# Input in bordered row pairs, two rounds written out, and a gated unit with 512-column taps

**Profile.** One profiled execution on the slowest core, in us unless ns is written; L12 is line 12 of the kernel. 1 busy time (PEld: TensorE's weight loads), 2 busy tenths in 40 slices (PEclk: granted clock), 3 DMA queues, 4 the chain that ended last, 5 costly groups with the idle time before them and its releaser, 6 DMA issues. The chain is left out here.

```text
span 15065.9 us, 198791 instructions
## 1 busy us (share of the span) xinstructions
PE 13251.9 (88%) x70654; PEld 7860.9 (52%) x70654; DVE 9261.9 (61%) x11249; ACT 6445.9 (43%) x8311; POOL 4476.5 (30%) x2460
## 2 busy tenths in 40 slices
PE   3989999799989979979997999899987888778887
PEld 2544555577754535545554777654453555235552
DVE  2545555466656645445554666566527999689993
ACT  1324555211122223335553111222246888578884
POOL 1320000233322223300001333222203777157770
PEclk9989999999999989979999999999999999999999
DMA  5432222344333324422222444333231000210005
GB/s 146 137 103 75 76 76 67 108 139 134 127 103 100 94 70 135 136 61 75 72 75 86 137 132 133 114 96 100 87 132 60 22 25 22 73 41 25 22 19 178
DMA packets 888842, 1360.92 MB, mean 90 GB/s; under 512 B 80368, under 2 KB 780336, under 8 KB 790192
## 3 DMA queue, kind: packets, MB, share of 16 engines
q1 hardware_dynamic: 888496, 1356.00, 29.4%
HBM read 834.49 MB, written 554.96 MB: 92 GB/s over the span
## 5 line engine op out<-in xcount | busy, mean ns | idle before, releaser
L1197 DVE TENSOR_REDUCE a_mx<-ps_p 128x8 f32<-128x512 f32 x2048 | 1320.5, 687 | 1323.4 <-PE ps_p L1092 1323.2
L1312 PE MATMUL ps_x<-x_xd,lepm 128*128 128x256 f32 x9216 | 2119.3, 379 | 0.0
L1312 PEld LDWEIGHTS ps_x<-x_xd,lepm 128*128 128x128 f32 x9216 | 1746.0, 189 | 267.1
L1161 ACT ACTIVATE a_pr<-ps_k 128x1024 f32<-128x1024 f32 x1024 | 1049.9, 1025 | 835.0 <-PE ps_k L1111 834.9
L1353 ACT COPY x_middle<-ps_x 128x512 f32<-128x512 f32 x256 | 150.0, 586 | 2414.3 <-PE ps_x L1312 2414.3
L1092 PE MATMUL ps_p<-a_kb,a_q 64*128 64x256 f32 x8192 | 1079.7, 383 | 87.0 <-issue 69.0
L1111 PE MATMUL ps_k<-a_qm,a_kb 64*128 64x512 f32 x4096 | 1136.7, 632 | 12.5 <-ACT a_pr L1161 12.5
L1092 PEld LDWEIGHTS ps_p<-a_kb,a_q 64*128 64x128 f32 x8192 | 795.8, 190 | 639.3 <-DVE a_mx L1197 311.2
L1374 DVE SCALAR_TENSOR_TENSOR x_partial<-x_middle,attb 128x256 f32<-128x256 f32 x256 | 188.7, 737 | 1211.2 <-ACT x_middle L1353 1211.2
L534 DVE RECIPROCAL x_sd<-x_sd 128x512 f32<-128x512 f32 x256 | 856.4, 3345 | 44.3 <-ACT x_sd L542 44.3
L2379 DVE RECIPROCAL den<-den 128x512 f32<-128x512 f32 x256 | 855.0, 3340 | 3.0 <-ACT den L2306 3.0
(11 more groups left out here) (379 smaller groups left out, 28905.5 us busy)
## 6 DMA issues: line engine op xcount, KB each, us to landing
xs<-IMG SPq DMA_DIRECT2D x192, 1024.0 KB, 4.9
AO<-a_ao SPq DMA_DIRECT2D x128, 1024.0 KB, 7.0
x_xs<-XH SPq DMA_DIRECT2D x64, 1280.0 KB
g_xs<-XH SPq DMA_DIRECT2D x64, 1280.0 KB
p_xs<-IMG SPq DMA_DIRECT2D x128, 576.0 KB
X<-p_x SPq DMA_DIRECT2D x64, 1024.0 KB
XH<-p_xh SPq DMA_DIRECT2D x64, 1024.0 KB, 3.9
a_xs<-XH SPq DMA_DIRECT2D x64, 1024.0 KB, 11.0
```

Of the source, the lines that this page charges most:

```text
L1161: nc.scalar.activation(pr[:, h, pair, :, :], pk[:, :, :], ACT.Exp).then_inc(S["probs_ready"], 1)
L1197: ins = nc.vector.reduce_max(mx[:, i % 2, 2 * g:2 * g + 2, 4 * k:4 * k + 4, 8], pp[:, k, :, :].rearrange("p t (h k) -> p t h k", h=4), AX.X)
L1312: mm = nc.tensor.matmul(px[:, k % 2, a, :], lepm[:, g, q, :], source(g), start=(a in (1, 2) and g == 0 and q == pair[0][0]), stop=(g == 2 ...
```

**Timings so far.**

| what | before |
|---|---|
| time, median of 3 runs (lowest to highest) | 15103.97 us (15077.61 to 15121.13) |
| profiled execution, its own time / its span | 15067.65 us / 15065.9 us |
| TensorE, VectorE, ScalarE, GpSimd busy, share of the span | 88%, 61%, 43%, 30% |
| gated unit, round 2, 9800 to 10880 us: VectorE gate product of 512 columns (L1526), mean | 678 ns |
| the same: VectorE sum of two SBUF tiles, 256 columns (L1510), mean; longest pair shown from 10301.34 us on | 680 ns; 2.55 us |
| the same: VectorE sum of SBUF and PSUM, 256 columns (L1519), mean | 413 ns |
| the same: GpSimd's four input sums per image and strip (L567 to L570), means | 2340, 2332, 2332, 2521 ns |
| the same: ScalarE Gelu of 512 columns (L1499), mean | 722 ns |

**Task.**

```python
for i in range(D):                                       # D = 2 rounds
    x = x + _conv(x, pos_w[i], pos_b[i], 1, groups=x.shape[1])
    y = x.transpose(0, 2, 3, 1)
    y = y + _attn(_ln(y, ...), ...)                      # windows, top-4 routing, 5x5 lepe
    y = y + _glu(_ln(y, ...), fc1_w[i], ..., fc2_b[i])
    x = y.transpose(0, 3, 1, 2)

def _glu(y, fc1_w, fc1_b, pw_w, dw_w, dw_b, fc2_w, fc2_b):
    t = y @ fc1_w + fc1_b
    xh, vh = jnp.split(t, 2, -1)                         # 128 channels each
    xh = _conv(xh.transpose(0, 3, 1, 2), pw_w, None, 0)  # 1x1
    xh = _conv(xh, dw_w, dw_b, 1, groups=dw_w.shape[0])  # depthwise 3x3
    xh = jax.nn.gelu(xh, approximate=False) * vh.transpose(0, 3, 1, 2)
    return xh.transpose(0, 2, 3, 1) @ fc2_w + fc2_b
```

**Patch.** Three things change. The host lays the input out in row pairs with a zero row above and below, the kernel reads it as `IMG[0]`, and the DMA copy and the border writes of `IMG[0]` are gone. The kernel-level loop over the two rounds becomes two written-out copies. In the gated unit the step is a quad of four row pairs: each tap is 512 columns wide in one of two PSUM tiles (`pa` for taps 1 and 0, `pb` for 2 and 3), the values and the projection of the quad before are placed between the taps in two halves, only tap 1 is copied out of PSUM, and VectorE reads taps 2, 0 and 3 from PSUM. `in_quads` is the helper that the positional stage uses already: `at(0)` is the current quad and `at(1)` the one before; `past(q, of, k)` is the count at which a semaphore with `of` steps per quad has done step k of quad q.

```diff
+def row_pairs(x):
+
+    pairs = x.reshape(N, C, RP, 2, W).transpose(0, 3, 1, 2, 4).reshape(N, P, RP, W)
+    return np.ascontiguousarray(np.pad(pairs, ((0, 0), (0, 0), (1, 1), (0, 0))))
...
-    IMG = dram("IMG", [D + 1, N, P, RP + 2, W])
+    IMG = [I["x"]] + [dram(f"IMG{i + 1}", [N, P, RP + 2, W]) for i in range(D)]
...
-                xv = I["x"].rearrange("n c (r p) w -> n p c r w", p=2)
-                for n in range(N):
-                    for p in range(2):
-                        sp.dma_start(IMG[0, n, 64 * p:64 * p + 64, 1:RP + 1, :], xv[n, p]).then_inc(s_init, 16)
-                        k += 1
                 sp.wait_ge(zeroed, 1)
                 for n in range(N):
-                    for a in [IMG[d, n] for d in range(D + 1)] + [XH[n], XH2[n]]:
+                    for a in [image[n] for image in IMG[1:]] + [XH[n], XH2[n]]:
...
-    with nc.Fori(0, D) as d:
+    for d in range(D):
...
-                                     IMG[d, n, 64 - 64 * j:128 - 64 * j, bass.ds(s * SRP + j, SRP + 1), :]
+                                     IMG[d][n, 64 - 64 * j:128 - 64 * j, bass.ds(s * SRP + j, SRP + 1), :]
...
-        middle = sbt(ph, "g_middle", [HID, 2, 2, COLS // 2])
-        partial = sbt(ph, "g_partial", [HID, 2, 2, COLS // 2])
-        xc = sbt(ph, "g_xc", [HID, 2, COLS])
-        ge = sbt(ph, "g_ge", [HID, 2, COLS])
+        middle = sbt(ph, "g_middle", [HID, 2, COLS])
+        partial = sbt(ph, "g_partial", [HID, 2, 2, COLS])
+        xc = sbt(ph, "g_xc", [HID, 2, 2 * COLS])
+        ge = sbt(ph, "g_ge", [HID, 2, 2 * COLS])
         gv = sbt(ph, "g_gv", [HID, 2, 2, COLS])
         xo = sbt(ph, "g_xo", [P, N, SRP, W])
-        pin = pst(ph, "ps_in", [HID, 2, 2, COLS // 2])
-        pout = pst(ph, "ps_out", [HID, 2, 2, COLS // 2])
+        pa = pst(ph, "ps_a", [HID, 2, COLS])
+        pb = pst(ph, "ps_b", [HID, 2, COLS])
         pv = pst(ph, "ps_v", [HID, 2, COLS])
...
-                def points(n, k, px, pair):
-                    above, here, below = (slice(UNIT * k + g, UNIT * k + g + UNIT) for g in range(3))
-                    for i, t in enumerate(pair):
-                        nc.tensor.matmul(px[:, 0, i, :], glum[LOWER, 0, 0, t, :], xd[LOWER, n, t, above, :],
-                                         start=True, stop=False)
-                        nc.tensor.matmul(px[:, 1, i, :], glum[UPPER, 1, 1, t, :], xd[UPPER, n, t, below, :],
-                                         start=True, stop=False)
-                        for par in range(2):
-                            mm = nc.tensor.matmul(px[:, par, i, :], glum[:, par, 1 - par, t, :], xd[:, n, t, here, :],
-                                                  start=False, stop=True)
-                    return mm
+                def point(n, k, px, t):
+                    above, here, below = (slice(4 * k + g, 4 * k + g + 4) for g in range(3))
+                    nc.tensor.matmul(px[:, 0, :], glum[LOWER, 0, 0, t, :], xd[LOWER, n, t, above, :], start=True, stop=False)
+                    nc.tensor.matmul(px[:, 1, :], glum[UPPER, 1, 1, t, :], xd[UPPER, n, t, below, :], start=True, stop=False)
+                    for par in range(2):
+                        mm = nc.tensor.matmul(px[:, par, :], glum[:, par, 1 - par, t, :], xd[:, n, t, here, :],
+                                              start=False, stop=True)
+                    mm.then_inc(S["points_done"], 1)
+
+                def values(n, k, q, h):
+                    pe.wait_ge(S["gated"], past(q, 2, h - 1))
+                    row = 4 * k + 2 * h + 1
+                    for par, hp in enumerate((UPPER, LOWER)):
+                        mm = nc.tensor.matmul(pv[:, par, :], gvm[hp, par, :], xs[hp, n, row:row + UNIT, 2:2 + W],
+                                              start=True, stop=True)
+                    mm.then_inc(S["vbranch_done"], 1)
+
+                def project(q, h):
+                    pe.wait_ge(S["gated"], past(q, 2, h))
+                    pe.wait_ge(S["out_ready"], past(q - 1, 2, h))
+                    for par, hp in enumerate((UPPER, LOWER)):
+                        mm = nc.tensor.matmul(po[hp, h, :], fc2[:, :], gv[:, h, par, :], start=True, stop=True)
+                    mm.then_inc(S["fc2_done"], 1)
 
                 def step(at):
                     if at(0):
-                        s, n, k, u = at(0)
+                        s, n, k, q = at(0)
                         if k == 0:
                             pe.wait_ge(S["tiles_ready"], s * N + n + 1)
-                        pe.wait_ge(S["middle_ready"], 2 * u - 1 + PD)
-                        points(n, k, pin, (1, 2)).then_inc(S["inner_done"], 1)
-                        pe.wait_ge(S["conv_ready"], 2 * u - 1 + PD)
-                        points(n, k, pout, (0, 3)).then_inc(S["xbranch_done"], 1)
-                        pe.wait_ge(S["gated"], 2 * u - 1 + PD)
-                        for par, hp in enumerate((UPPER, LOWER)):
-                            mm = nc.tensor.matmul(pv[:, par, :], gvm[hp, par, :],
-                                                  xs[hp, n, UNIT * k + 1:UNIT * k + 1 + UNIT, 2:2 + W], start=True, stop=True)
-                        mm.then_inc(S["vbranch_done"], 1)
+                        pe.wait_ge(S["even_ready"], past(q - 1))
+                        point(n, k, pa, 1)
                     if at(1):
-                        _, n, k, u = at(1)
-                        pe.wait_ge(S["out_ready"], u + FREE)
-                        pe.wait_ge(S["gated"], 2 * u + 1 + PD)
-                        for par, hp in enumerate((UPPER, LOWER)):
-                            mm = nc.tensor.matmul(po[hp, k % 2, :], fc2[:, :], gv[:, k % 2, par, :], start=True, stop=True)
-                        mm.then_inc(S["fc2_done"], 1)
-
-                in_steps(pe, 1, step)
+                        _, m, j, p = at(1)
+                        values(m, j, p, 0)
+                    if at(0):
+                        pe.wait_ge(S["conv_ready"], past(q - 1, 2, 1))
+                        point(n, k, pb, 2)
+                    if at(1):
+                        project(p, 0)
+                        values(m, j, p, 1)
+                    if at(0):
+                        pe.wait_ge(S["middle_ready"], past(q, 2, 1))
+                        point(n, k, pa, 0)
+                    if at(1):
+                        project(p, 1)
+                    if at(0):
+                        pe.wait_ge(S["partial_ready"], past(q))
+                        point(n, k, pb, 3)
+
+                in_quads(pe, 1, step)
 
             @block.gpsimd
             def _(pool):
                 input_sums(nc, pool, S, xs, xd, lambda s: s * 32 + 32,
-                           lambda s, n: ("xbranch_done", first_unit(s, n) + LAST))
+                           lambda s, n: ("points_done", past((s - 1) * QBODY + n * QUADS + QUADS - 1, 4, 3)))
 
             @block.scalar
             def _(act):
                 def step(at):
-                    _, n, k, u = at(0)
-                    act.wait_ge(S["inner_done"], u + DONE)
+                    if at(1):
+                        q = at(1)[3]
+                        for par in range(2):
+                            act.wait_ge(S["gated"], past(q - 1, 2, 1))
+                            act.wait_ge(S["conv_ready"], past(q, 2, par))
+                            nc.scalar.activation(ge[:, par, :], xc[:, par, :], ACT.Gelu, bias=dwb[:, 0:1]
+                                                 ).then_inc(S["gelu_ready"], 1)
+                    if at(0):
+                        q = at(0)[3]
+                        act.wait_ge(S["partial_ready"], past(q - 1))
+                        act.wait_ge(S["points_done"], past(q, 4, 0))
+                        for par in range(2):
+                            nc.scalar.copy(middle[:, par, :], pa[:, par, :]).then_inc(S["middle_ready"], 1)
+
+                in_quads(act, 1, step)
+
+            @block.vector
+            def _(dve):
+                def both(par):
+                    return xc[:, par, :].rearrange("p (w e) -> p e w", e=2)
+
+                def odd(q):
+                    dve.wait_ge(S["points_done"], past(q, 4, 3))
                     for par in range(2):
-                        act.wait_ge(S["partial_ready"], 2 * (u - 1) + par + PD)
-                        nc.scalar.copy(middle[:, par, :, :], pin[:, par, :, :]).then_inc(S["middle_ready"], 1)
+                        nc.vector.tensor_tensor(both(par)[:, 1, :], partial[:, par, 1, :], pb[:, par, :], ALU.subtract
+                                                ).then_inc(S["conv_ready"], 1)
+
+                def gate(q, h):
+                    dve.wait_ge(S["gelu_ready"], past(q, 2, 1))
+                    dve.wait_ge(S["vbranch_done"], past(q, 2, h))
+                    dve.wait_ge(S["fc2_done"], past(q - 1, 2, h))
                     for par in range(2):
-                        act.wait_ge(S["gated"], 2 * (u - 1) + par + PD)
```

(109 more changed lines are left out.)

**Forecast.** TensorE was taken to set the pace in the gated unit, with the input copy on the path at the start. 15104 - 210 - 40 - 137 gave about 14720 us, range 14640 to 14810.

**After the run.** The edit saved 2.7% of the run time.

| | before | after |
|---|---|---|
| time, median of 4 runs each (lowest to highest) | 15103.9 us (15077.61 to 15121.13) | 14692.74 us (14668.04 to 14707.57) |
| ratio after / before, 95% interval | | 0.9728 [0.9708, 0.9747] |
| span of the profiled execution | 15065.9 us | 14684.8 us |

The kernel became 2.7% faster, 411 us by the medians and 381 us by the two profiled executions. The 30 us between the two figures are scatter: the profiled execution of the kernel before lay 36 us under its median, that of the changed kernel 6 us under its own.

A forecast was written before the change was run, and what follows sets the result against it.

The forecast's parts named there:

- wider taps: Gated unit: a 512-column tap takes 2.97 us where two of 256 took 3.38; 1.64 us per quad, 210 us saved.
- weights that load ahead: Gated unit: values precede half-array matmuls twice per quad, sparing 0.20 us each; up to 51 us saved, 40 counted.
- the missing copy: Kernel start: first weight work no longer waits until 154.10 us; an estimated 17 us remain, so 137 us go.
- Writing out the rounds: Loop over the two rounds: written-out copies execute the same work, so nothing was counted.
- The slack of the other engines: Gated unit: VectorE has about 9.2 us of work per 15.7 us quad; Gelu chain ends 1.6 us before TensorE needs it.
- The way to slower: Gated unit: GpSimd bursts delay the Gelu chain 7.8 us in each of 64 bursts, about 15220 us; chance of slower 0.02.

**Why the prediction was right.**

The forecast was 14720 us with a range of 14640 to 14810, as 15104 less 210 us for wider taps, 40 us for weights that load ahead, and 137 us for the missing copy. Measured were 14692.74 us. The three terms were right in mechanism and nearly so in size. That their sum of 387 us comes as close to the 381 us between the profiled executions is partly luck: the gated unit and the start gave 398 us, and 17 us went back in stages that the forecast counted as unchanged.

**The main cause is fewer changes of the array's shape on an engine that is busy all the time, and it is worth 259 of the 381 us between the two profiled executions.** The gated units went from 1167.5 and 1154.7 us to 1036.3 and 1027.2. TensorE alternates there between half-array and full-array matmuls, and each change of shape costs 0.20 to 0.22 us (0.16 into the projection). The weight loads show how: after a change the next weights start loading only with their own matmuls, while weights of an unchanged shape load 0.42 us ahead, under the matmuls before them. The lower price into the projection fits a price made up of the late load, since its weights have half the columns and load in less time (134 against 184 ns on average in the kernel before); no run varied the columns, so that part isn't shown. The change halves the number of changes per quad of four row pairs from 20 to 10: wider taps take it to 12, and placing the values ahead of a tap's half-array matmuls takes away two more. The Trainium skill says in "TensorEngine Tiling (Array Packing)", Key Properties, that changing the tiling mode (here the part of the array that a matmul uses) drains TensorE. The trace agrees that each such change costs time, 0.20 us on average.

Four kernels stand on one line: 32 passes of 512 columns at 2 x 0.213 us (0.213 us per 256 columns; two passes per fp32 matmul; passes side by side on different halves count once) plus 0.20 us per change on average.

| kernel | changes of shape per quad | sum, us | measured quad, us |
|---|---|---|---|
| before | 20 | 17.63 | 17.68 |
| before, reordered so that equal shapes stand side by side (256-column taps kept) | 12 | 16.03 | 16.08 |
| after, with the second half of the values put ahead of the first projection | 11 | 15.83 | 15.83 |
| after | 10 | 15.63 | 15.62 |

**Width is the means, not the cause.** With 256-column taps kept and only the order of the matmuls changed, the kernel took 14899.1 us, 176 us less than before on the same chip, and its two gated units lost 200 us, three quarters of what the whole change took from them. So the price was per change of shape, as the prediction read it from the difference between 256 and 512 columns, and not per matmul.

**The wider taps** were forecast at 1.64 us per quad, 210 us, and the equal shapes side by side at two times 0.20, up to 51 us, of which 40 were counted. The quad fell by 2.06 us, 128 x 2.06 = 264 us, so the whole of the second term came. The two stages lost 259: the other 5 us went back at their ends, where TensorE waits 4.8 us per stage for the last gate products and waited 2.1 us before.

**The copy** was forecast at 137 us, with a start of 17 us as an estimate. The first weight work moved from 154.10 to 14.47 us, 139.6 us, and with the old gated unit put back the kernel took 14939.35 us, 136 less than before on the same chip. All of it is on the path: in the trace of the kernel before no engine works from 1.14 us until then, only transfers run.

**Writing out the rounds** was counted as nothing. The stages of round 1 outside the gated unit changed by 1.3 us. Those of round 2 were 21.5 us longer in the profiled execution, all and more of it in mixing (1575 against 1548 us); but mixing takes 1507 to 1575 us in the five profiled executions (the kernels before and after and three variants), on average the same with the loop (1557.6 us) and without it (1557.2), and is no longer in the second round than in the first when the old gated unit is put back. So no price of the writing out was seen, with the scatter of mixing as the limit of what could be.

**The slack of the other engines** was forecast as 9.2 us of VectorE work per quad, at 0.64 us per 512 columns, and 1.6 us between the end of the Gelu chain and the matmuls that need it. The 0.64 stands in no row of the table, where the gate product takes 0.678 us on average; but two such steps in a row take 1.28 to 1.30 us together in the changed kernel. VectorE is busy 8.9 us per quad there (568.4 us in 64 quads). In one quad of the second round the first gate products end at 10016.29 us, 1.36 us before the projection that reads them starts at 10017.65; what they waited for last were the values on TensorE itself:

```profile
10015.00 1.29 DVE L1538 TENSOR_TENSOR g_gv<-ps_v,g_ge 128x512 f32<-128x512 f32 x2 [2.74 <-PE ps_v L1460]
```

So the slack was of the forecast's size, and no matmul waits for another engine between the start and the end of the stage.

**The way to slower** was that GpSimd's 9.5 us bursts stretch VectorE's sums and hold up the Gelu chain. It did not come. Sums before (L1510 reads two SBUF tiles, L1518 one SBUF tile and PSUM) and after (L1547); the three times are minimum, median and maximum in ns:

```profile
L1510 DVE TENSOR_TENSOR g_partial<-g_middle x512: 409/418/2558, 4388.4 to 10875.5; 128x256 f32<-128x256 f32 x171
L1518 DVE TENSOR_TENSOR g_xc<-g_partial,ps_out x512: 405/416/437, 4391.5 to 10877.9; 128x256 f32<-128x256 f32 x171
L1547 DVE TENSOR_TENSOR g_partial<-g_middle,ps_b x256: 679/684/690, 4248.5 to 10488.0; 128x512 f32<-128x512 f32 x128
```

Of the sums that read two SBUF tiles before, the longest took 2558 ns at a median of 418, and all 124 that took over 1.3 times their median overlapped a GpSimd sum in time. In the changed kernel every sum of the gated unit reads one operand from PSUM, and the tap sums take 679 to 708 ns throughout, bursts or not. The diff shows this: tap 2 is no longer copied out of PSUM. The prediction's rival took a stretch that only one kind of operand had shown and laid it on all. The sums that read PSUM had been even before the change too, 404 to 440 ns, and at most 433 ns under a GpSimd sum, so the trace could have ruled it out.

**What to carry to other kernels.**

Where TensorE is busy all the time and alternates between half-array and full-array matmuls, count the changes of shape, not the matmuls. Put equal shapes side by side first, since reordering alone gave 200 of the 259 us here, and widen or interleave after that. Take a fixed cost from two sizes of the same piece in one trace, and check it with a kernel that changes the count at equal work.

A change of a few tenths of a per cent is read from its stage when another stage scatters more than that.

**What was not expected of the hardware.**

Outside the changed parts the profiled executions differ most in a stage that the change doesn't touch. Mixing took 1506.5 to 1575.4 us in ten stages of five kernels, with the same code in all, while the rest of a round outside the gated unit took 2644 to 2655 us; the granted clock was 0.99 to 1.00 in the longest and the shortest. In the stage of 1575 us TensorE idles 51.6 us before the norm's matmul for VectorE's `x_xr`, in that of 1507 us 4.1 us (waits of TensorE in either: total us, times, longest us):

```profile
PE ps_c L525 <- DVE x_xr L537: 51.6, 27, 3.0
PE ps_c L525 <- DVE x_xr L537: 4.1, 3, 2.7
```

VectorE is busy 985 us in the long one and 915 us in the short one for the same instructions, and single sums of it (`x_x`, median 692 ns) take up to 4.1 us, as in the kernel before. The long ones meet GpSimd's instructions: in all ten stages every sum of two SBUF tiles that took over 1.3 times its median (85 to 90 of 381) overlapped one in time, and those that overlapped none took at most 694 ns. What the long ones take beyond their medians adds up to 194.5 us in the stage of 1575 us and to 124.3 in that of 1507, a difference of 70 us where the stages differ by 69. The other eight stages lie between the two in both figures, so the traces put the scatter on how these sums meet GpSimd. No run here moved or removed GpSimd's work, and why the meetings differ from execution to execution stays open.
